# A fused two-layer block (cross attention, mixture of experts, adapter attention, second mixture): the shared expert run beside the last scatters, softmax division and output bias moved inside stage one, identity products added on TensorE

**Trace summary.** How to read it: one execution, slowest core, us unless ns; L and a number is a source line. 1 busy time by engine, 2 the same in 40 slices (tenths; PEclk the granted TensorE clock), 3 DMA queues, 4 the chain that set the end, 5 groups by cost and what they waited for, 6 DMA issues and landing times. The chain is left out here.

```text
span 1146.0 us, 19863 instructions
## 1 busy us (share of the span) xinstructions
PE 859.1 (75%) x6136; PEld 510.9 (45%) x6136; DVE 667.0 (58%) x1919; ACT 537.4 (47%) x1721; POOL 473.0 (41%) x620
## 2 busy tenths in 40 slices
PE   4465647306777773699899998999989998998496
PEld 2343434205545441245545454554444554454263
DVE  3747574700122223566787787877778778887232
ACT  2241414101111111477776776767777777776010
POOL 0043526271000002646555665657555665330134
PEclk9666667557899996599999999999999999999599
DMA  7967000000587733502221232122320223000431
GB/s 265 245 196 240 2 1 0 1 0 23 159 247 208 238 106 98 193 17 36 45 27 32 40 53 34 25 37 44 53 27 21 47 44 44 9 20 11 129 108 48
DMA packets 40052, 90.93 MB, mean 79 GB/s; under 512 B 11440, under 2 KB 25637, under 8 KB 36291
## 3 DMA queue, kind: packets, MB, share of 16 engines
q1 hardware_dynamic: 25410, 64.06, 18.8%
q0 software_dynamic: 12288, 24.16, 11.6%
q10 hardware_dynamic: 2304, 2.10, 0.5%
HBM read 69.27 MB, written 34.64 MB: 91 GB/s over the span
## 5 line engine op out<-in xcount | busy, mean ns | idle before, releaser
L1071 ACT ACTIVATE pc<-bank,nm 128x128 f32<-128x128 f32 x1024 | 294.4, 385 | 73.0 <-DVE nm L1272 72.2
L1272 DVE TENSOR_REDUCE nm<-bank 128x4 f32<-128x512 f32 x256 | 176.1, 688 | 71.7 <-PE bank L1467 63.7
L1444 PE MATMUL bank<-idn,pc 128*128 128x128 f32 x1024 | 171.3, 292 | 51.2 <-ACT pcT L1052 36.0
L1444 PEld LDWEIGHTS bank<-idn,pc 128*128 128x128 f32 x1024 | 113.8, 146 | 173.8 <-issue 78.8
L249 POOL DMA_INDIRECT xslots<-row,slot x96 | 93.7, 976 | 162.3 <-DVEq L434 134.3
L1467 PE MATMUL bank<-kb,qT 32*128 32x512 f32 x512 | 146.0, 655 | 4.0 <-DVEq L1329 3.8
L940 POOL DMA_INDIRECT yk<-yslots,idx x96 | 99.1, 1032 | 38.1 <-issue 25.4
L1453 PE MATMUL bank<-pcT,vv 128*32 128x128 f32 x2048 | 111.4, 290 | 0.3 <-ACT pcT L1052 0.3
L1246 DVE COPY pcT<-bank 128x512 f32<-128x512 f32 x128 | 88.1, 689 | 21.8 <-PE bank L1444 14.5
L1267 DVE TENSOR_TENSOR bank<-bank,mk 128x512 f32<-128x512 f32 x128 | 88.4, 691 | 20.1 <-PE bank L1467 16.9
L689 PE MATMUL bank<-xT,sgu 128*128 128x128 f32 (+1 forms) x384 | 56.5, 314 | 53.8 <-DVEq L659 36.0
(11 more groups left out here) (229 smaller groups left out, 1472.6 us busy)
## 6 DMA issues: line engine op xcount, KB each, us to landing
wgu<-in_w_gu SPq DMA_DIRECT2D x16, 1408.0 KB, 9.9
wd<-in_w_d SPq DMA_DIRECT2D x16, 704.0 KB
rows<-zrow SPq DMA_DIRECT2D x20, 257.0 KB
xslots<-zrow SPq DMA_DIRECT2D x16, 160.0 KB, 5.4
xs<-xslots POOLq DMA_DIRECT2D x16, 160.0 KB, 4.4
xe<-rows SPq DMA_DIRECT2D x8, 258.0 KB, 3.6
X<-in_x SPq DMA_DIRECT2D x4, 512.0 KB, 5.7
CX<-in_ctx SPq DMA_DIRECT2D x4, 512.0 KB, 6.6
```

The lines of the kernel that those rows point to most:

```text
L1071: last = sc.activation(pr[u % 4][:, h, :], score[u % 4][:, h * P:(h + 1) * P], ACT.Exp, bias=nm[:, u % 4, h:h + 1])
L1272: v.tensor_reduce(nm[:, u % 4, :], sp4, axis=AX.X, op=ALU.max, negate=True).then_inc(s["nm_ready"], 1)
L1444: last = t.transpose(trp[:, h * P:(h + 1) * P], pr[w % 4][:, h, :], idn[:, :])
```

**Old kernel.**

| part | from, to (us in the span) | what is seen |
|---|---|---|
| stage one, compute | 0 to 229.6 | TensorE's granted clock 0.91 in 0:40, then 0.62, 0.63, 0.71, 0.68 in the next stretches of 40 us |
| last scatters | 228.3 to 258.6 | 24 indirect DMAs, one each 1.28 us; TensorE, VectorE and ScalarE do nothing from 229.6 to 262.0 |
| stage two, shared expert for 4 batches | 262.0 to 292.7 | clock 0.64 in 260:280 |
| stage two, 16 steps | 293.9 to 437.7 | 12 with a shared part; the next stage begins at 439.7 |
| stages three and four | 439.7 to 1146 | |

**Computes.**

```python
# _L0_xattn_ref, per batch; input1 = layernorm(x), input2 = ctx
theta_x = einsum('ld,bdt->btl', theta_w, input2) + theta_b
phi_x   = einsum('ld,bdt->blt', phi_w, input1) + phi_b[:, None]
p       = softmax(einsum('btl,bls->bts', theta_x, phi_x), axis=-1)
g_x     = einsum('ld,bdt->btl', g_w, input1) + g_b
t_x     = einsum('bts,bsl->blt', p, g_x)
h       = relu((t_x - mu) * rsqrt(var + 1e-5) * ln_gamma + ln_beta)
w_t     = einsum('ol,blt->bot', out_w, h) + out_b[None, :, None]
return w_t + input2
# _L0_ffn_ref: 64 experts, top 6, capacity 32 each, plus a shared expert of width 352
buf = zeros(E, CAP+1, H).at[flat_i, slot].set(x[token_ids])
y   = (silu(buf @ w_gate) * (buf @ w_up)) @ w_down
shared = silu(x @ sw_gate) * (x @ sw_up) @ sw_down
return combine(y) + shared
# the block
x = x + tanh(g_xattn[0]) * xattn(layernorm(x), ctx)
x = x + tanh(g_ffn[0])   * ffn(layernorm(x))
# two more residual steps follow (adapter attention, second mixture), not touched
```

**Patch.** Five things. (1) The compute engines enter stage two on a semaphore of their own (`routed_over`, three counts: ScalarE, VectorE, TensorE), while SyncE and GpSimd still wait for all five. (2) The shared expert runs for AHEAD = 6 batches ahead of the steps, with two pairs of PSUM banks, so that the gates of batch b + 1 stand ahead of the down product of batch b; 10 steps carry a shared part, and in a step the shared down product stands behind the expert's gates. (3) RW goes from 5 to 4, which makes room in SBUF for tiles that now outlive stage one. (4) In stage one the division by the softmax sum moves from ScalarE to VectorE, the layer norm of the next turn's x moves from there to behind the second norm, the output bias becomes a row of the weights against a row of ones, and ctx is added by an identity product into the same PSUM bank, so that one VectorE operation for each batch is left of two. (5) `keep_going` puts identity products, whose results nobody reads, at six places of TensorE's stream in each turn.

```diff
-RW = 5
+RW = 4
+AHEAD = 6
@@ stage one, scalar
-                def over_sum(it, p):
-                    act.wait_ge(s["rin_ready"], it * W1 + p + 1)
-                    for c in range(2):
-                        last = sc.activation(pr[p][:, c, :], pr[p][:, c, :], ACT.Copy, scale=rin[:, p, c:c + 1])
-                    last.then_inc(s["pn_ready"], 1)
...
+                act.sem_inc(routed_over, 1)
                 act.sem_inc(stage_over, 1)
@@ stage one, vector
                         dve.wait_ge(s["p_ready"], it * W1 + p + 1)
-                        v.reciprocal(rin[:, p, :], psm[:, p, :]).then_inc(s["rin_ready"], 1)
-                    if more:
-                        norm_x(it + 1)
+                        v.reciprocal(rin[:, p, :], psm[:, p, :]).then_inc(dve_done, did.one())
+                        dve.wait_ge(dve_done, did.n)
+                        for c in range(2):
+                            last = v.tensor_scalar(pr[p][:, c, :], pr[p][:, c, :], rin[:, p, c:c + 1], None, ALU.mult)
+                        last.then_inc(s["pn_ready"], 1)
...
                         dve.wait_ge(s["w_ready"], it * W1 + p + 1)
-                        v.scalar_tensor_tensor(wx[p % 2][:, :], bank_b[p][:, 0:H], ob[:, 0:1], CX[:, bass.ds(it * W1 + p, 1), :].rearrange("p a h -> p (a h)"), ALU.add, ALU.add).then_inc(dve_done, did.one())
-                        if p:
-                            gated(it, p - 1)
-                        dve.wait_ge(dve_done, did.n)
-                    gated(it, W1 - 1)
+                        xb = X[:, bass.ds(it * W1 + p, 1), :].rearrange("p a h -> p (a h)")
+                        v.scalar_tensor_tensor(xb, bank_b[p][:, 0:H], tanh_g[:, 0:1], xb, ALU.mult, ALU.add).then_inc(dve_done, did.one())
...
                         v.tensor_scalar(row[:, p, 0:H], X[:, bass.ds(it * W1 + p, 1), :], mv[:, p, 0:1], rstd[:, p:p + 1],
                                                 ALU.subtract, ALU.mult).then_inc(s["xn2_ready"], 1)
+                    if more:
+                        norm_x(it + 1)
@@ stage one, tensor
+                def keep_going(bank, n):
+                    for _ in range(n):
+                        t.matmul(bank[:, 0:P], idn[:, :], idn[:, :], start=True, stop=True)
+
                 for it in range(NIT):
+                    def context(p):
+                        t.matmul(bank_b[p][:, 0:H], idn[:, :], CX[:, bass.ds(it * W1 + p, 1), :].rearrange("p a h -> p (a h)"), start=True, stop=False)
...
                         pe.wait_ge(s["gx_sb"], it * W1 + p + 1)
+                        if p == 0:
+                            keep_going(bank_b[0], 6)
                         pe.wait_ge(s["pn_ready"], it * W1 + p + 1)
...
+                    keep_going(bank_b[0], 6)
                     pe.wait_ge(s["st2_ready"], it + 1)
                     pe.sem_inc(pe_passed, 1)
...
+                    keep_going(bank_b[0], 10)
+                    for p in range(W1):
+                        if p < W1 - 1:
+                            context(p)
                     for p in range(W1):
                         pe.wait_ge(s["h_ready"], it * W1 + p + 1)
-                        t.matmul(bank_b[p][:, 0:H], ow[:, :], hh[p][:, :], start=True, stop=True).then_inc(s["w_ready"], 1)
+                        if p == W1 - 1:
+                            context(p)
+                        t.matmul(bank_b[p][:, 0:H], ow[:, :], hh[p][:, :], start=False, stop=True).then_inc(s["w_ready"], 1)
+                    keep_going(bank_a[0], 20)
                     for p in range(W1):
                         pe.wait_ge(s["xn2_ready"], it * W1 + p + 1)
...
                     for p in range(W1):
+                        if p % 2 == 0:
+                            keep_going(bank_a[0], 8 - 2 * p)
                         pe.wait_ge(s["mb_ready"], it * W1 + p + 1)
...
+                pe.sem_inc(routed_over, 1)
                 pe.sem_inc(stage_over, 1)
@@ stage two
-            gate_bank, up_bank = pb[1], pb[5]
+            gate_bank, up_bank = (pb[1], pb[6]), (pb[5], pb[7])
...
-                    step(n // R2, n % R2, n < N2 - 1, n < N2 - 2, n < N2 - R2)
+                    step(n // R2, n % R2, n < N2 - 1, n < N2 - 2, n + AHEAD < B)
@@ stage two, vector
                     if has1:
                         hidden(j + 1, (r + 1) % R2, it * 16 + 16 + 16 * ((r + 1) // R2))
+                    if j and j - 1 + AHEAD < B:
+                        shared_sum(j - 1 + AHEAD, 0)
...
-                    if shared or r == 0:
-                        shared_sum(j - 1 + R2)
                     if shared:
-                        shared_hidden(j + R2, q)
+                        shared_hidden(j + AHEAD, 0)
@@ stage two, tensor
-                pe.wait_ge(stage_over, 5)
+                pe.wait_ge(routed_over, 3)
...
                     q, n = r % 2, it * R2 + r + 1
-                    if shared or r == 0:
-                        shared_down(n - 2 + R2, 1 - q)
                     if has1:
                         gates(n + 1)
+                    if n > 1 and n - 2 + AHEAD < B:
+                        shared_down(n - 2 + AHEAD, 0)
                     pe.wait_ge(s["hm_ready"], n)
...
-                        shared_gates(n - 1 + R2)
-
-                for b in range(R2):
+                        shared_gates(n - 1 + AHEAD, 0, n + AHEAD)
+
+                for b in range(AHEAD):
+                    shared_gates(b, b % 2, max(b, 1))
                     if b:
                         shared_down(b - 1, (b - 1) % 2)
-                    shared_gates(b)
+                shared_down(AHEAD - 1, (AHEAD - 1) % 2)
                 rows(0, 16)
```

More of the change, by code:

```diff
@@ L116, in build @@
         tanh_made, hgate_made, shared_in = sem("tanh_made"), sem("hgate_made"), sem("shared_in")
-        stage_over = sem("stage_over")
+        stage_over, routed_over = sem("stage_over"), sem("routed_over")
         block = whole.enter_context(nc.Block())
@@ L129, in build @@
         sdn = sb("sdn", [P, 3, H], where=phase12)
+        sg = [sb(f"sg{q}", [P, 3, P], where=phase12) for q in range(2)]
+        row = sb("row", [P, W1, ROW], where=phase12)
+        slot8 = sb("slot8", [P, W1, 8], U32, where=phase12)
         CONSTS1 = 16 * 13
@@ L141, in build @@
             gam, bet = (sb(n, [LAT, H], where=ph) for n in ("gam", "bet"))
-            ow, ob = sb("ow", [LAT, P], where=ph), sb("ob", [P, 1], where=ph)
+            ow = sb("ow", [LAT + 1, P], where=ph)
             mean64 = sb("mean64", [LAT, LAT], where=ph)
@@ L146, in build @@
             xn = [sb(f"xn{p}", [P, H], where=ph) for p in range(W1)]
-            wx = [sb(f"wx{p}", [P, H], where=ph) for p in range(2)]
             th = [sb(f"th{p}", [LAT, 2 * H], where=ph) for p in range(W1)]
@@ L151, in build @@
             prT = [sb(f"prT{p}", [P, 2, H], where=ph) for p in range(W1)]
-            hh = [sb(f"hh{p}", [LAT, H], where=ph) for p in range(W1)]
-            row = sb("row", [P, W1, ROW], where=ph)
+            hh = [sb(f"hh{p}", [LAT + 1, H], where=ph) for p in range(W1)]
             st = sb("st", [P, W1, 6], where=ph)
@@ L172, in build @@
             names = ["x_in", "xn_ready", "pt_ready", "gxp_ready", "pt_sb", "gx_sb", "sc_ready", "nm_ready",
[L173 removed]
+                     "p_ready", "pn_ready", "ptr_ready", "prT_sb", "tx_ready", "st2_ready", "mu_ready",
                      "hn_ready", "h_ready", "w_ready", "xn2_ready", "xt_ready", "xT_sb", "lg_ready",
@@ L235, in _ @@
                 pool.wait_ge(pool_done, did.n)
+                for p in range(W1):
+                    gp.memset(hh[p][LAT:LAT + 1, :], 1.0).then_inc(pool_done, did.one())
+                pool.wait_ge(pool_done, did.n)
                 gp.memset(ones_b[:, :], 1.0).then_inc(pool_done, did.one())
@@ L288, in _ @@
                         act.wait_ge(s["hn_ready"], it * W1 + p + 1)
-                        sc.activation(hh[p][:, :], hh[p][:, :], ACT.Relu).then_inc(s["h_ready"], 1)
+                        sc.activation(hh[p][0:LAT, :], hh[p][0:LAT, :], ACT.Relu).then_inc(s["h_ready"], 1)
                     for p in range(W1):
@@ L329, in norm_x @@
                                         ALU.subtract, ALU.mult).then_inc(s["xn_ready"], 1)
-                def gated(it, p):
-                    xb = X[:, bass.ds(it * W1 + p, 1), :].rearrange("p a h -> p (a h)")
-                    v.scalar_tensor_tensor(xb, wx[p % 2][:, :], tanh_g[:, 0:1], xb, ALU.mult, ALU.add).then_inc(dve_done, did.one())
                 def step(it, more):
@@ L360, in step @@
                     dve.wait_ge(s["mu_ready"], it + 1)
-                    v.tensor_copy(mv[0:LAT, :, :], bank_b[0][0:LAT, 0:2 * W1].rearrange("p (w t) -> p w t", t=2)).then_inc(dve_done, did.one())
+                    v.tensor_copy(mv[0:LAT, :, :], bank_b[W1 - 1][0:LAT, H:H + 2 * W1].rearrange("p (w t) -> p w t", t=2)).then_inc(dve_done, did.one())
                     dve.wait_ge(dve_done, did.n)
@@ L369, in step @@
                     for p in range(W1):
```

(68 more changed lines are left out.)

5 lines of the change are left out of this document (1 added, 4 removed).

**Effect.** Faster: a run takes 3.4% less time than it did.

The changed kernel takes 1109.07 us (median; 1103.59 to 1114.15), the kernel before 1147.82 beside it: ratio 0.9663, 95% interval 0.9586 to 0.9739. That is 39 us less; 68 were forecast (1143 to 1075), and the time lies above the range of 1056 to 1096.

The account below looks back on a forecast made before the run. Stage two was taken as bound by loading 12 sets with the rows (29 MB) behind six passes hidden beside the scatters. 1143 less 56 (stage two) and 12 (stage one, 3 a turn) gave 1075 us, range 1056 to 1096.

Parts of the forecast that it names:

- 56 in stage two: Stage two ends near 384 us instead of 439.7, its start unmoved: 56 us gained in all.
- The six shared passes: Start of stage two: six passes fill idle time from 229.6 us, end at 265 to 275; 26 us gained, less a few.
- The two lengths that the forecast gave a pass: Shared passes in stage two: each needs about 4.5 us of TensorE at full clock, 7.6 at half; six need 35 to 45.
- the slots put as readable at about 266: Start of the expert steps: the first scattered slots are readable at about 266 us, when the six passes end at 265 to 275.
- A step with a shared part falls from 10.4 to 9.0 us: Stage two's steps: the down product behind the expert's gates saves some 1.5 us; ten such and six at 3.1 make 109 us.
- The loads of twelve sets hold the steps up: Stage two: 12 sets with the rows, 29 MB at 260 to 290 GB/s, need 101 to 113 us; 116 taken from 268.
- Stage one gains 12 us: Stage one: division, bias, norm and clock terms together put at 3 us a turn, 12 us in all.
- 3 to 4 us of clock a turn: Stage one: if identity products lift TensorE's clock from 0.65 towards 1, projections and other products gain 3 to 4 us each turn.
- 2 from the division: Stage one: the division leaves ScalarE's chain, so the products after it start about 2 us earlier.
- 1.7 from the bias: Stage one: one VectorE operation less for each batch gives 1.7 us.
- 2 to 3 for the norm moved in three turns: Stage one: the norm, moved behind the second norm, costs 2 to 3 us in three turns.
- The forecast's slow way: Half clock stays, twenty identity products outlast a 6.4 us wait, turns lose 8 us, loads stall steps: 1160 us; slower 0.02.

**Why the prediction was right in its direction and wrong in its size.**

The forecast was 1075 us (1143 less 56 in stage two and 12 in stage one); measured was 1109 beside 1148 for the kernel before, a ratio of 0.9663 (0.9586 to 0.9739), so a gain of 39 us for the 68 forecast. The measured gain has two causes of about equal size. Stage one's edits, put into the old kernel alone, give 0.9834, about 19 us. The rest, 0.9663 against 0.9834 or about 20 us, is stage two, and in the traces it is the steps of experts: from the first gate product to the last down product they take 122.3 us instead of 143.2. The main cause of the miss is one wait that was not seen.

**The six shared passes (the shared expert of one batch each) run in the idle time beside the scatters, 26 us gained: failed.** In the changed kernel they begin at 257.9 us, 4.2 us after the last scatter is issued; before it was 4.3. VectorE's part of stage two opens with `wait_ge(consts_in, CONSTS1 + 16)`, a wait for the constant qrt, and SyncE loads qrt only behind the old barrier, once all scatters have landed (256.13 us in the trace). Only then comes VectorE's first `sem_inc(x_summed)`, and TensorE's first gates wait for it. The prediction took the new semaphore `routed_over` for the whole of the dependence, without following each engine's waits from there to its first product. With that one line moved behind the passes they run from 226.1 to 256.4 us and the kernel takes 1085.7 us, 23 less, ratio 0.9451; the first expert product then follows the last scatter by 7.4 us instead of 35.2. The passes themselves were put too long: 35 to 45 us for six were said, 30.3 were measured, 4.9 us a pass at a clock of 1.00.

The two lengths that the forecast gave a pass, 4.5 us of TensorE at full clock and 7.6 at half, stand in the trace of before. The first pass there takes 5.46 and 2.17 us (7.63), with the clock at 0.50 over the longer of the two and 0.69 over the shorter, and the third 2.93 and 1.56 (4.49), with the clock at 1.00 in 281.7:287.6:

```profile
262.00 5.46 PE L689 MATMUL bank<-xT,sgu 128*128 128x128 f32 x24 [36.00 <-DVEq L659]
270.14 2.17 PE L697 MATMUL bank<-sdn,sg 128*128 128x256 f32 x6 [2.68 <-DVEq L631]
...
281.72 2.93 PE L689 MATMUL bank<-xT,sgu 128*128 128x128 f32 x24 [0.63 <-DVEq L639]
285.99 1.56 PE L697 MATMUL bank<-sdn,sg 128*128 128x256 f32 x6 [1.34 <-DVEq L631]
```

Six at full clock make 27 us, six at half 46. With the wait moved, TensorE is busy for 27.0 us over the six passes, at a mean clock of 0.95. For the slots put as readable at about 266, the trace of before has the first four loads of rows from them issued at 261.1 to 262.8 and landed 2.5 to 3.0 us later.

With the wait moved the gain is 63 us, near the 68 forecast, but partly by luck: stage one gives 19 us where 12 were forecast, and stage two then gives about 44 where 56 were.

**A step with a shared part falls from 10.4 to 9.0 us: right in direction, too small.** It takes 7.61 us. Only 1.5 us were counted, for the down product behind the expert's gates. In the old order TensorE waited in each step 1.29 us ahead of the shared gates and 1.34 ahead of the shared down product; in the new one it waits at neither, and is busy 19.3 of 20 us where it was 14.05.

**The loads of twelve sets hold the steps up, which then take 116 us: right in mechanism, 6 us short (122.3 us measured).** DMA share is 0.98 at 299 GB/s in 300:320. The ten shared steps still run at TensorE's pace, but the loads fall behind meanwhile, and the last five steps wait 19.9 us for weights. With a third of the loads' bytes taken away (wait moved), the stretch falls from 123.3 to 99.7 us and the last steps to 3.17 us each. From the first load's issue to the first product on the last set it is 114 us at 260 GB/s, where 101 to 113 at 290 to 260 were forecast. What was mis-sized is the 3 us or more put on top of that: 1.5 us pass before the first load is issued, and 6.7 us of work follow on the last set.

**Stage one gains 12 us, by 3 to 4 us of clock a turn, 2 from the division, 1.7 from the bias, against 2 to 3 for the norm moved in three turns: too small, and summed wrongly.** These terms do not add up to the 3 us a turn that were put in: over four turns they come to between 18 and 25 us. Alone, stage one gives 19 us, so the terms did better than the sum. In how they come about they were off: among turns whose scores run at full clock (3.72 us), the third takes 48.6 us with these edits alone and 54.0 before. From the end of the scores to the end of the product with the softmax it is 8.3 us instead of 12.5; transposes and router products take 3.1 instead of 5.3, at a clock of 1.00 instead of 0.50; the moved norm costs 4.0 between router product and counting, not 2 to 3. The forecast's slow way, in which twenty identity products take 9 us (40 records, at the 0.23 us that each of 24 took at 262.00 in the trace of before) and outlast their wait, hardly came: they take 4.6 to 7.0 us in the traces, and in one turn of the changed kernel they hold the transposes up by 0.8 us.

What the forecast did not have is that a turn's start has two speeds. Projections and scores take 12 to 15 us or 19, with TensorE busy throughout and its clock at 0.50 in the latter (fourth turn of the changed kernel). Two of four turns of the changed kernel start slow in its trace, so stage one ends only 4 us earlier there; in the run of stage one alone no turn's scores are slow, and it is 17 us. Which speed comes varies with the same code from one execution to another (two slow starts, two and none), and in the changed kernel's fourth turn 18.9 us of work in 19 did not bring the clock above 0.50.

**What the identity products are worth.** In the old kernel they give 0.5% (0.9949, 0.9916 to 0.9981), and the other edits of stage one without them give nothing that can be told (0.9963, 0.9909 to 1.0017); both together give 1.7%. In the changed kernel, taking the products out costs 30 us (1139.3): in the trace all four turns then start slow, and the first three take 58 us each. So neither share of stage one's gain can be given to the products or to the other edits alone; what the products are worth depends on what stands around them. Why a given turn starts slow is not settled: the same code started slow in two turns of one execution and in none of another. In every turn after the first the start follows a stretch, from the router products to the first projection, in which TensorE waits in part for VectorE's routing: it is busy 0.8 of 6.1 us in the kernel before, 4.5 of 9.4 to 10.1 in the changed kernel, 3.4 to 3.5 of 6.0 to 6.1 with the identity products alone. The twelve identity products that stand there were only taken out with all the others, and their number and order were not varied.

**What to carry to other kernels.**

When a barrier is relaxed, follow every wait of every engine from it to its first instruction that matters, constants included: one load of 2 KB behind the old barrier cost 23 us of overlap here. A stage whose compute gets faster should be weighed against its loads at the rate seen in its own trace (here 114 us for twelve sets at 260 GB/s), with the work before the first load and behind the last one added. Terms of a forecast should be summed again before it is given: here they came to 18 to 25 us and 12 were put in. Where the clock takes either of two levels, as here 0.50 and 1.00, one trace of each kernel isn't a measurement of a stage: three turns of equal work took 49.1, 56.5 and 49.4 us within one execution, and the same stage one issued its last scatter at 253.5 us in one execution and at 241.9 in another.

**What the runs showed of the hardware that was not expected.**

TensorE stayed at half clock through 18.9 us of nearly unbroken matrix products in some turns (0.50 over 170:189 in the changed kernel), and in others went to full clock 3.5 to 10 us after the same products' start (12 to 15 us for that work against 19): in the run of stage one alone the fourth turn reads 0.50 in 165.1:168.6 and 0.99 in 168.6:173.1, the second 0.50 in 63.2:73.0 and 1.00 in 74.2:77.9.

With the identity products alone in the old kernel, two turns opened at full clock (0.65 us for the first pair of products, against 1.11 at half), fell to half within about 1 us while TensorE went on working (0.94 in 70:71, then 0.50 in 71:74 with TensorE busy throughout), and rose again some 3 us later (0.85 in 74:75, 1.00 in 75:76). The clock fell during work there; in the 4 us ahead of the first of these turns (66:70) TensorE had been busy for 1.55.

In the first turn the clock column reads 1.00 over 14:33 in the changed kernel, while the scores' products there last as long (7.19 us for 16 records) as those of the last turn at 0.50. In that window the products' durations tell the level and the column does not.
